# VectorE's tail reordered, and the second tile's down matmuls of the feed-forward part moved behind the last gate chunk

### What is the reference?

```python
xn = layernorm(x) * g_norm
q, (k, v) = xn @ Wq, split(xn @ Wkv)            # 16 query heads, one k and one v
sim  = 16 * l2norm(q) @ l2norm(k).T
out  = softmax(sim) @ v                          # 16 heads side by side
x = layernorm(x + layernorm(out @ Wout) * g_out)
h = silu((x @ w_gate) * s_gate) * ((x @ w_up) * s_up)     # int8 weights, 256 -> 1024
x = layernorm(x + (h @ w_down) * s_down)                  # 1024 -> 256
```

### What was edited?

There are four edits. At the start VectorE normalizes the first half of the keys (k_norm) ahead of the split of the fourth group of rows (x_split), and two matmuls without a use ahead of the first scores are left out. In the written-out last part VectorE's instructions come in another order. The projection of the very last item is issued behind the first gate chunk instead of the second. In the second half of the feed-forward part only the first row tile's down matmuls follow the gate chunks four chunks later; those of the second row tile are held back until behind the last gate chunk, and the last four chunks' down matmuls then come in pairs of chunks, tile by tile.

```diff
@@ -171,7 +171,7 @@
 
         CONSTS, F_DMAS, F_CASTS = 6, 6, 6
 
-        AT_START, AT_X, AT_KEYS = 11, (2, 4), 2
+        AT_START, AT_X = 11, (2, 4)
 
         def item_of(n):
             if n < LAST:
@@ -646,8 +646,8 @@
             k_norm_sum(0)
             qt_split(0, 0, ps_s[0][:, 0:OWN])
             q_norm(0, 1)
+            k_norm(0, ps_out)
             x_split(3)
-            k_norm(0, ps_out)
             kt_split(0, ps_s[1][:, 0:OWN])
             v_split(0, ps_out)
             qt_split(0, 1, ps_s[1][:, OWN:W])
@@ -769,16 +769,16 @@
             out_split(2 * k - 1)
             q_norm_sum(k + 1)
             p_split(n + 2)
-            sum_unit(2 * k, 2)
+            q_norm(k + 1)
             den_inverse(2 * k - 1)
             p_split(n + 3)
+            sum_unit(2 * k, 2)
+            y_add(2 * k - 1)
             sum_unit(2 * k, 3)
-            sum_fold(2 * k)
-            y_add(2 * k - 1)
-            q_norm(k + 1)
             p_split(LAST)
             for hd in range(2):
                 qt_split(k + 1, hd, ps_aux[:, hd * OWN:(hd + 1) * OWN])
+            sum_fold(2 * k)
             p_split(LAST + 1)
             sum_half(WHOLE)
             fold_half(WHOLE)
@@ -787,12 +787,12 @@
             den_inverse(2 * k)
             p_split(LAST + 3)
             sum_half(WHOLE + 1)
-            fold_half(WHOLE + 1)
-            wo_split(k + 1)
             out_split(WHOLE)
             y_add(2 * k)
+            fold_half(WHOLE + 1)
             p_split(LAST + 4)
             den_inverse(WHOLE)
+            wo_split(k + 1)
             p_split(LAST + 5)
             sum_half(WHOLE + 2)
             fold_half(WHOLE + 2)
@@ -804,8 +804,8 @@
             sum_half(WHOLE + 3)
             fold_half(WHOLE + 3)
             out_split(WHOLE + 2)
+            den_inverse(WHOLE + 2)
             y_add(WHOLE + 1)
-            den_inverse(WHOLE + 2)
             y_add(WHOLE + 2)
             dve.wait_ge(y_added, WHOLE + SPLIT)
             rows_moments(0, rows_stats(0, 0))
@@ -815,8 +815,8 @@
             summed = rows_residual(0, centred)
             rows_moments(0, rows_stats(0, summed))
             sum_half(WHOLE + 4)
+            fold_half(WHOLE + 4)
             rows_norm(0)
-            fold_half(WHOLE + 4)
             y_add(WHOLE + 3)
             den_inverse(WHOLE + 4)
             out_split(WHOLE + 4)
@@ -1040,7 +1040,6 @@
             k_transpose(0, ps_s[1][:, 0:OWN])
             q_transpose(0, 1, ps_s[1][:, OWN:W])
             kv_project(1, ps_aux, range(PT, HT))
-            warm_up(AT_KEYS, ps_s[0][:, OWN:W], warm)
             scores(0)
             pe.wait_ge(qt_lo, 2)
             scores(1)
@@ -1097,12 +1096,12 @@
                                             start=(c == 0 and a == 1), stop=(c == C - 1 and a == 0))
                 ins.then_inc(gu_mm, 1)
 
-            def down(u):
+            def down(u, ts=range(PT)):
                 g, o = chunk(u)
                 pe.wait_ge(h_lo[u], 1)
                 if u == 0:
                     pe.wait_ge(y_added, ITEMS)
-                for t in range(g * PT, (g + 1) * PT):
+                for t in range(g * PT + ts.start, g * PT + ts.stop):
                     for a in (1, 0):
                         ins = pe.matmul(down_out(t), h[a][:, o, t * P:(t + 1) * P], wd[:, o, :],
                                         start=(o == 0 and a == 1), stop=(o == KO - 1 and a == 0))
@@ -1180,12 +1179,15 @@
                     down(KO - 1)
                 if u == 0:
                     denominators(ITEMS - 1)
-                if u == 1:
                     project(ITEMS - 1)
                 if u % KO >= LAG:
-                    down(u - LAG)
-            for u in range(2 * KO - LAG, 2 * KO):
-                down(u)
+                    down(u - LAG, range(PT if u < KO else 1))
+            for u in range(KO, 2 * KO - LAG):
+                down(u, range(1, PT))
+            for u in range(2 * KO - LAG, 2 * KO, 2):
+                for t in range(PT):
+                    for beside in range(2):
+                        down(u + beside, range(t, t + 1))
 
 
 # ---- launch: core 2b + i has batch b's rows, its own half i of the queries first ----
```

### What did one profiled run look like?

One profiled execution on the slowest core, in us unless ns is written; L12 is line 12 of the kernel. 1 busy time (PEld: TensorE's weight loads), 2 busy tenths in 40 slices (PEclk: granted clock), 3 DMA queues, 4 the chain that ended last, 5 costly groups with the idle time before them and its releaser, 6 DMA issues.

```text
span 299.9 us, 4537 instructions; the slowest of 8 cores (298.8 to 299.9 us)
## 1 busy us (share of the span) xinstructions
PE 283.6 (95%) x1699; PEld 247.1 (82%) x1699; DVE 267.0 (89%) x425; ACT 189.8 (63%) x250; POOL 32.6 (11%) x57
## 2 busy tenths in 40 slices
PE   6979999999999999999999999999989899999991
PEld 4878878887888788878887888788879798899891
DVE  3887799989997999799979997999798988889795
ACT  2467969595969596959675957594748553524560
POOL 2371200020002000200020002000200000302022
PEclk9999999999999999999999999999999999999997
DMA  5930200100020001000100010000000000000011
GB/s 149 266 76 3 65 8 1 50 22 0 0 63 9 0 3 48 22 2 0 51 20 2 0 35 2 1 0 2 1 0 2 0 2 0 3 1 0 2 35 35
DMA packets 10021, 7.37 MB, mean 25 GB/s; under 512 B 3856, under 2 KB 9488, under 8 KB 10000
## 3 DMA queue, kind: packets, MB, share of 16 engines
q1 hardware_dynamic: 9728, 7.09, 8.4%
q10 hardware_dynamic: 272, 0.00, 0.1%
HBM read 6.56 MB, written 0.52 MB: 24 GB/s over the span
## 4 chain that ended last, share of the span: by engine, by line
PE 58%; DVE 23%; issue 8%; ACT 6%; POOL 1%; DMA 1%; POOLq 0%; DVEq 0%; ACTq 0%
PE ps_out L998 18%; PE ps_s L974 15%; PE ps_aux L948 7%; DVE sum_a L583 5%; DVE acc_y L615 5%; PE ps_aux L1017 4%; PE ps_s L1096 3%; DVE p_lo L572 3%; ACT p_hi L404 2%; PE ps_aux L955 2%; ACT p L403 2%; PE ps_aux L1006 2%; DVE den L602 1%; DMA x_own<-in_L_attn_x_dram 1%; PE ps_aux L1107 1%
## 5 line engine op out<-in xcount | busy, mean ns | idle before, releaser
L403 ACT ACTIVATE p<-ps_s 128x1024 f32<-128x1024 f32 x60 | 61.8, 1030 | 44.8 <-PE ps_s L974 44.7
L572 DVE TENSOR_TENSOR p_lo<-p,p_hi 128x1024 fp32r<-128x1024 f32 x60 | 73.1, 1218 | 12.3 <-ACT p_hi L404 12.3
L404 ACT ACTIVATE p_hi<-ps_s 128x1024 fp32r<-128x1024 f32 x60 | 61.7, 1028 | 0.0
L974 PE MATMUL ps_s<-qT_lo,kT_hi 128*128 128x512 f32 (+1 forms) x152 | 54.6, 359 | 0.0
L974 PE MATMUL ps_s<-qT_hi,kT_lo 128*128 128x512 f32 (+1 forms) x152 | 54.4, 358 | 0.0
L974 PE MATMUL ps_s<-qT_hi,kT_hi 128*128 128x512 f32 (+1 forms) x152 | 54.3, 357 | 0.0
L998 PE MATMUL ps_out<-p_hi,v_lo 128*128 128x512 f32 (+1 forms) x136 | 51.9, 382 | 0.0
L998 PE MATMUL ps_out<-p_lo,v_hi 128*128 128x512 f32 (+1 forms) x136 | 50.1, 369 | 0.0
L998 PE MATMUL ps_out<-p_hi,v_hi 128*128 128x512 f32 (+1 forms) x136 | 50.0, 367 | 0.0
L974 PEld LDWEIGHTS ps_s<-qT_lo,kT_hi 128*128 128x128 f32 x152 | 28.7, 189 | 4.6
L974 PEld LDWEIGHTS ps_s<-qT_hi,kT_lo 128*128 128x128 f32 x152 | 28.7, 189 | 4.4
(11 more groups left out here) (165 smaller groups left out, 562.5 us busy)
## 6 DMA issues: line engine op xcount, KB each, us to landing
wq_raw<-in_L_attn_Wq_dram SPq DMA_DIRECT2D x8, 256.0 KB, 4.2
wo_raw<-in_L_attn_Wout_dram SPq DMA_DIRECT2D x8, 256.0 KB, 3.4
x_own<-in_L_attn_x_dram SPq DMA_DIRECT2D x2, 256.0 KB, 4.2
x_other<-in_L_attn_x_dram SPq DMA_DIRECT2D x2, 256.0 KB, 3.7
out_dram<-y SPq DMA_DIRECT2D x4, 128.0 KB, 1.7
wkv_raw<-in_L_attn_Wkv_dram SPq DMA_DIRECT2D x1, 256.0 KB, 4.8
wi_gate<-in_L_ffn_w_gate_dram SPq DMA_DIRECT2D x1, 256.0 KB, 5.1
wi_up<-in_L_ffn_w_up_dram SPq DMA_DIRECT2D x1, 256.0 KB, 5.5
```

The source lines that it names most:

```text
L403: act.activation(p32[n % NB][:, :], ps_s[n % 2][:, :], ACT.Exp, scale=SCALE)
L404: act.activation(p_hi[n % NB][:, :], ps_s[n % 2][:, :], ACT.Exp, scale=SCALE).then_inc(p_done, 1)
L572: nc.vector.tensor_tensor(p_lo[n % NB][:, :], p32[n % NB][:, :], p_hi[n % NB][:, :], ALU.subtract).then_inc(p_lo_done, 1)
L974: ins = pe.matmul(ps_s[n % 2][:, j * (W // per):(j + 1) * (W // per)], kT[a][:, (j0 + j) * P:(j0 + j + 1) * P], qT[k % 2][w][:, hd, q], st ...
```

### What were the times without the change?

| | before |
|---|---|
| time, median of 3 | 302.48 us |
| profiled execution: its own time | 301.83 us |
| profiled execution: span of the slowest core | 299.9 us (cores 298.8 to 299.9) |
| granted TensorE clock, mean of each core | 0.992 to 0.997 |
| busy in the span: TensorE matmuls / VectorE / ScalarE / GpSimd | 95% / 89% / 63% / 11% |
| chain that ended last: TensorE / VectorE / issue / ScalarE | 58% / 23% / 8% / 6% |

### Faster or slower?

New time over old: 0.987, so faster.

| | before | after |
|---|---|---|
| time, median | 302.45 us (six executions, 302.33 to 302.8) | 298.49 us (five executions, 297.52 to 299.73) |
| ratio, 95% interval | | 0.987 (0.9847 to 0.9893) |
| profiled execution: its own time | 301.83 us | 298.49 us |
| span, slowest core / median of the 8 cores | 299.9 / 299.55 us | 296.6 / 295.2 us |
| matmuls / VectorE, busy us | 283.6 / 267.0 | 282.8 / 266.8 |

The change makes the kernel 4.0 us faster, 1.3%. A sixth execution of the changed kernel took 328.41 us, with a granted clock of 0.82 on half of its cores; the median of all six is 298.72 us, and the times and ratios here are those of the executions without such a disturbance.

What follows compares the result with a forecast made beforehand. TensorE, busy 95% of the span, was taken to set the end nearly everywhere. Gains of 2.4 + 0.2 + 0.6 + 0.6 + 0.2 = 4.0 us, cut to 3.5 us for new waits, gave 299.0 us, between 298.1 and 300.8.

Steps and rivals of the forecast that it cites:

- The two long stops: TensorE's 1.2 us stop before the last query pair's transposes and 1.4 us stop for the added projection go: 2.4 us.
- The stop for the inverse of the sums: TensorE's 0.7 us stop stays: the projection needs both the inverse and the add, which the change only swaps.
- The fold moved into the wait for GpSimd: Of TensorE's 0.3 us stop for p_sum some 0.2 us go, as the fold moves into a wait for GpSimd.
- The projection moved up by a chunk: One gate chunk earlier, it brings the second half's rows sooner; the 0.7 us before their transposes mostly go: 0.6 us.
- The start: Keys' normalization no longer waits for a 0.87 us split; the 1.58 us before key transposes shrink, 0.6 us reaching first scores.
- The end: In the final 18 matmuls of 2.52 us, the first tail tile finishes two matmuls sooner: 0.2 us.
- The sum and the discount: The gains sum to 4.0 us; part is lost to new waits on later splits, so 3.5 us was taken.

### Why was the prediction right, and where it was not?

The main cause of the gain is the order of VectorE's instructions in the last part. TensorE, which does not stop in the loop over the heads, stopped there 1.2 us for a normalized q and 1.4 us for an added projection; each was done by VectorE behind sums, folds or a split that nothing was waiting for yet. With that order alone the kernel took 299.56 us against 302.51 us before, 3.0 of the 4.0 us that the whole change gained; with everything but that order it took 301.34 us.

**The two long stops (forecast 2.4 us).** Right in its mechanism, a little small. (The forecast counted four operations that the normalized q passes; in the diff it passes six calls: three of sums and their fold, an add, an inverse and a split.) Putting only q and the add behind it ahead of the sums shortened the way from the last q projection to the q transposes by 1.35 us, and the later stop stayed (1.3 us). Putting only the add of head 12 ahead of a fold and a weight split shortened the way from these transposes to the first half's row transposes by 1.46 us. They add up, although VectorE is 89% busy and does the same work, because VectorE had gaps of its own: before, it waited 1.03 us at 225.6 us and 1.23 us at 246.8 us for ScalarE, which waited for TensorE. After the change the first is 0.18 us and the second is gone. With only q and its add moved, the first gap closed and the second stayed. The traces show VectorE starting its instructions in the order of the program, the q of 1.22 us behind sums it does not need. The Trainium skill's page "TensorE: Matmul & The Clock Gate" says so in the table at its head, where the queues of VectorE, ScalarE and GpSimd are strict first in, first out; this case's trace agrees.

**The stop for the inverse of the sums (forecast: stays).** Right: 0.7 us before and after. TensorE waits for both the inverse and the add that changed places with it.

**The fold moved into the wait for GpSimd (forecast 0.2 us).** Right in size, though no run moved this fold alone. With it and the inverse in their new places beside the two larger moves, the first half's rows came 0.35 us later and the way from them to the second half's rows was 0.53 us shorter than before, 0.18 us net. The fold did not fit into the wait whole: VectorE had waited 0.86 us for GpSimd there, and its two operations take 0.69 and 0.42 us.

**The projection moved up by a chunk (forecast 0.6 us).** This step failed. The way from the first half's row transposes to those of the second half shows it: without VectorE's new order it fell by only 0.11 us (17.29 to 17.18 us), with that order by 0.23 us more than through the order by itself (16.76 to 16.53 us), and the stop of 0.7 us before the row transposes stayed 0.7 us. The forecast took the rows' chain to begin with the projection. But the projection went ahead of gate chunk 1 on TensorE, so the silu of chunk 1 came later, and VectorE's product of chunk 1 stands ahead of the rows' statistics in its list: it waited 0.49 us (0.33 us in the whole change), and the rows with it. With the statistics put ahead of that product and of a low part on VectorE, the same way fell by another 0.48 us, to 16.05 us; how much of this is the wait and how much the two operations themselves is not shown.

**The start (forecast 0.6 us).** Right: on core 7 the way from the first row transposes to the second key transposes took 19.28 us instead of 19.89 us. Four cores of that execution took 19.25 to 19.28 us; the other four lost some or all of the gain again (19.34 to 20.62 us), one of them at a lower clock (below), the others for reasons that no run took apart. By the waits the two matmuls left out gave nothing: the first scores came 0.43 us sooner behind the key transposes, and the second key transposes then waited 0.85 instead of 0.36 us for VectorE.

**The end (forecast 0.2 us).** Right in kind, 0.34 us. The last gate chunk ends six down matmuls sooner (11.18 us behind the row transposes against 11.91 us), and the third row tile, the first of the second half, then needs 2.91 us for 22 matmuls instead of 2.52 us for 18. Two matmuls at 0.12 us are 0.24 us. The rest fits shorter waits for the last low parts, which no run took apart: from the start of the first of these matmuls to that of the last, 2.38 us passed before, 0.34 us more than 17 steps of 0.12 us, and 2.78 us after, 0.26 us more than 21 steps.

**The sum and the discount.** The forecast summed 4.0 us and took off 0.5 us for new waits on splits that come later. There were none: no wait for a low part of p appears in TensorE's list. The terms measured add to 1.35 + 1.46 + 0.18 + 0.23 + 0.61 + 0.34 = 4.17 us, and the medians of the cores' spans in the profiled executions fell by 4.35 us. The time, which is that of the slowest core, fell by 4.0 us (302.45 to 298.49 us; by 3.7 us, to 298.72 us, in the medians of all executions). So the sum came out, and the 0.5 us between the predicted 299.0 us and 298.49 us is the discount. That the sum came out is partly luck: the two long stops and the end gave 0.55 us more than forecast, and the projection 0.37 us less.

### What carries over to other kernels?

Where the busiest engine stops for a nearly as busy one, list for each stop what stood ahead of the awaited instruction on the other engine, and move what nobody waits for behind it. Here the stops did not come back later because the other engine had gaps of its own that went with them; look for such gaps first. Where an instruction is moved up on one engine, look at what it now delays there, and whether the result of that stands ahead of the chain on the next engine. Judge steps of a few tenths by stretches between marks on one core, since the time of the slowest core scatters by more.

### What did the runs show of the hardware?

The slowest core after the change (core 2) was slow because of its start. Its first row transposes came behind 2.11 us without a matmul, against 1.38 us on the slowest core before (core 7). They did not come later than there (7.72 us against 7.89 us): the 11 matmuls without a use that open the program were done sooner, in 4.15 us instead of 5.06 us. Core 2 by stretches (start:end, length, busy time and instructions of TensorE matmuls, weight loads, VectorE, ScalarE, GpSimd, then the granted clock, DMA share, GB/s):

```profile
5.70:7.70 2.00, 0.00 (x0) 0.01 (x1) 1.65 (x7) 0.63 (x1) 1.73 (x4) 1.00 0.32 83
7.70:9.00 1.30, 1.28 (x6) 1.20 (x7) 1.16 (x3) 0.19 (x1) 0.11 (x1) 0.55 0.98 346
9.00:11.00 2.00, 2.00 (x8) 1.68 (x7) 1.41 (x5) 1.72 (x5) 0.00 (x0) 0.50 1.09 377
11.00:13.00 2.00, 2.00 (x15) 1.84 (x14) 1.97 (x7) 0.29 (x1) 0.90 (x2) 0.94 1.09 317
```

TensorE stood still until 7.72 us, and then ran at half clock (1.2 GHz) until shortly after 11 us, with 8 matmuls in the two microseconds from 9 us. On core 7 before, the same stretches show 1.00 throughout, with 11 matmuls from 9 to 11 us. The Trainium skill's page "TensorE: Matmul & The Clock Gate", in its part on the clock gate, says that the throttled state is the default and that activity releases it. The rows agree as far as they go: the clock fell behind the stop and came back while matmuls ran; that the throttled state is the default they do not show. The start of this core, from the first row transposes to the second key transposes, took 20.20 us against 19.28 us on core 7 of the same execution: 0.9 us, more than the start's edits gained. That the change made such a start more likely is not shown: with VectorE's order alone, where the start is the old one, core 1 had it too (0.79 from 7 to 15 us, behind a stop of 1.96 us).
